# Counting edges later on TensorE, scaling four chunks early on ScalarE, storing earlier on VectorE, one-hot planes in runs of four

### What does this kernel compute?

```python
h = (x_flat @ W_gat).reshape(M, HEADS, NUM_EXPERTS)
e = leaky_relu(a_src[src] + a_dst[dst], negative_slope=0.2)
ee = exp(e - segment_max(e, dst)[dst])
alpha = ee / (segment_sum(ee, dst)[dst] + 1e-16)
agg = segment_sum(h[src] * alpha[:, :, None], dst).reshape(M, 16) + b_gat
scores = layernorm(agg, ln_gamma, ln_beta).reshape(M, HEADS, NUM_EXPERTS).mean(1)
topk_s, topk_i = top_k(scores, 2)
w = softmax(topk_s, axis=-1)
for ei in range(NUM_EXPERTS):
    g = where(topk_i == ei, w, 0.0).sum(-1)
    hh = gelu(x @ W1[ei] + b1[ei], approximate=False)
    out = out + g[..., None] * (hh @ W2[ei] + b2[ei])
# the kernel returns x + out, back in channel order
```

### What was edited?

Runs of four edges in place of two lie side by side in a one-hot plane, so a matmul of the count reads every fourth element instead of every second. `count_hot(0)` moves from the end of `experts(0)` into `experts(1)`, `count_hot(1)` from ahead of `experts(2)` into `experts(3)`, and `count_hot(2)` behind `experts(4)`. ScalarE's calls are put in another order and it scales four chunks (`EARLY`) alone in place of two. VectorE stores chunks 0 to 5 ahead of `ranks(2)` in place of behind `gates(2)`.

```diff
-RUN = 2
+RUN = 4
-EARLY = range(2)
+EARLY = range(4)
...
@@ TensorE
                     experts(0, 1)
-                    pe.wait_ge(s_small, SMALLS)
-                    mm(hist_ps, zero_b[:, :], zero_b[:, :], start=True, stop=False).then_inc(s_hist, 1)
-                    count_hot(0)
...
             pe.wait_ge(s_tn, J - 1)
-            experts(1)
+            experts(1, 0, 3)
+            pe.wait_ge(s_small, SMALLS)
+            mm(hist_ps, zero_b[:, :], zero_b[:, :], start=True, stop=False).then_inc(s_hist, 1)
+            count_hot(0)
+            experts(1, 3)
+            experts(2)
+            experts(3, 0, 2)
             count_hot(1)
-            experts(2)
-            experts(3, 0, 3)
+            experts(3, 2)
+            experts(4)
             count_hot(2)
-            experts(3, 3)
...
-            with pe.Fori(4, J) as j:
+            with pe.Fori(5, J) as j:
                 experts(j)
@@ ScalarE
             outputs(0)
             hidden(1, 1, EXPERTS)
+            hidden(2, 0, 1)
+            outputs(1)
+            hidden(2, 1, 2)
             relayout(0)
-            outputs(1)
-            weights(0)
-            hidden(2, 0, EXPERTS)
+            hidden(2, 2, EXPERTS)
             hidden(3, 0, 1)
             outputs(2)
-            hidden(3, 1, 3)
-            relayout(1)
-            weights(1)
-            hidden(3, 3, EXPERTS)
+            weights(0)
+            hidden(3, 1, EXPERTS)
             hidden(4, 0, 1)
-
             outputs(3)
             hidden(4, 1, 3)
+            relayout(1)
+            hidden(4, 3, EXPERTS)
+            outputs(4)
+            weights(1)
+            hidden(5, 0, 3)
             act.wait_ge(s_flag, 1)
...
             finish_exp(0)
-            hidden(4, 3, EXPERTS)
-            hidden(5, 0, 1)
-            outputs(4)
-            finish_gate(0)
-            hidden(5, 1, 2)
-            scale_early(0, 0)
-            hidden(5, 2, 3)
-            scale_early(0, 1)
             hidden(5, 3, EXPERTS)
-            scale_early(0, 2)
             hidden(6, 0, 1)
-            relayout(2)
             outputs(5)
             hidden(6, 1, 2)
+            finish_gate(0)
+            relayout(2)
+            hidden(6, 2, 3)
+            scale_early(0, 0)
+            hidden(6, 3, EXPERTS)
+            scale_early(0, 1)
             weights(2)
-            scale_early(0, 3)
-            hidden(6, 2, 3)
-            scale_early(1, 0)
-            hidden(6, 3, EXPERTS)
-            finish_exp(1)
             hidden(7, 0, 1)
             outputs(6)
+            scale_early(0, 2)
+            hidden(7, 1, 2)
+            scale_early(0, 3)
+            finish_exp(1)
+            hidden(7, 2, 3)
+            scale_early(1, 0)
+            hidden(7, 3, EXPERTS)
             scale_early(1, 1)
-            hidden(7, 1, 2)
             relayout_last(1)
+            outputs(7)
             finish_gate(1)
+            scale_early(1, 2)
             weights_last(1)
-            hidden(7, 2, 3)
-            scale_early(1, 2)
-            hidden(7, 3, EXPERTS)
             scale_early(1, 3)
-            outputs(7)
-            scale(2)
-            scale(3)
+            scale_early(2, 0)
+            scale_early(2, 1)
+            scale_early(2, 2)
+            scale_early(2, 3)
+            scale_early(3, 0)
             relayout_last(0)
+            scale_early(3, 1)
+            scale_early(3, 2)
             weights_last(0)
             finish_exp(2)
+            scale_early(3, 3)
             scale(4)
             scale(5)
             finish_gate(2)
@@ VectorE
             sums_last(1)
+            store(0)
+            store(1)
             dve.wait_ge(s_d, done[0])
             logits_last(0)
...
             shares(2)
+            store(2)
             sums_last(0)
...
+            store(3)
             scores(2)
+            store(4)
+            store(5)
             ranks(2)
             gates(2)
-            for j in range(2):
-                store(j)
             for j in LATE:
                 mix(j)
-            for j in range(2, J):
+            for j in LATE:
                 store(j)
```

### Where does the old version spend its time?

How to read it: one execution, slowest core, us unless ns; L and a number is a source line. 1 busy time by engine, 2 the same in 40 slices (tenths; PEclk the granted TensorE clock), 3 DMA queues, 4 the chain that set the end, 5 groups by cost and what they waited for, 6 DMA issues and landing times.

```text
span 394.6 us, 6690 instructions
## 1 busy us (share of the span) xinstructions
PE 344.5 (87%) x2034; PEld 231.9 (59%) x2034; DVE 317.3 (80%) x1377; ACT 227.3 (58%) x448; POOL 208.3 (53%) x243
## 2 busy tenths in 40 slices
PE   4989899999999999889089859999997988879926
PEld 2744455656556554448086656859574745549926
DVE  0599999999996999979938989997849068852985
ACT  4567677777777767452004614254567698678520
POOL 3213172727243512017778777777777777795020
PEclk9899999999999999999779969999999999969976
DMA  6940000000083000041111001100121011100014
GB/s 218 409 139 2 0 2 0 2 2 0 5 127 42 2 0 2 1 34 9 8 10 7 11 7 9 8 9 9 9 12 8 8 7 9 9 4 0 2 54 159
DMA packets 14522, 13.36 MB, mean 34 GB/s; under 512 B 8716, under 2 KB 12564, under 8 KB 14103
## 3 DMA queue, kind: packets, MB, share of 16 engines
q1 hardware_dynamic: 10390, 11.64, 10.8%
q0 software_dynamic: 4096, 1.32, 5.7%
HBM read 10.42 MB, written 2.52 MB: 33 GB/s over the span
## 4 chain that ended last, share of the span: by engine, by line
DVE 65%; PE 20%; issue 7%; ACT 4%; DMA 3%; POOL 0%; POOLq 0%; DVEq 0%; SPq 0%; ACTq 0%
DVE work L1329 8%; DVE work L1335 8%; DVE work L1172 6%; DVE work L1168 6%; DVE work L1110 6%; DVE work L1106 5%; PE bank L725 4%; PE bank L703 4%; PE bank L715 4%; PE bank L828 3%; DVE half_k L1106 2%; DVE work L1228 2%; DVE prod L1488 2%; DVE numb L1491 2%; DVE work L1361 1%
## 5 line engine op out<-in xcount | busy, mean ns | idle before, releaser
L596 POOL DMA_INDIRECT G<-feat_d,slot_s x128 | 133.6, 1044 | 46.5 <-issue 38.7
L950 ACT ACTIVATE hid<-bank,b_sb 128x512 f32<-128x512 f32 x64 | 42.7, 691 | 68.3 <-PE bank L703 68.2
L703 PE MATMUL bank<-xc,w_sb 128*128 128x512 f32 (+1 forms) x128 | 62.9, 618 | 9.6 <-ACT hid L950 9.6
L759 PE MATMUL bank<-work 128*128 128x512 f32 x128 | 66.4, 601 | 3.2 <-POOL work L537 1.6
L715 PEld LDWEIGHTS bank<-w_sb,hid 128*128 128x128 f32 x512 | 61.1, 194 | 10.6 <-issue 9.6
L715 PE MATMUL bank<-w_sb,hid 128*128 128x128 f32 x512 | 62.7, 278 | 0.0
L914 ACT ACTIVATE work<-bank 128x512 f32<-128x512 f32 x64 | 38.3, 601 | 19.1 <-PE bank L751 18.2
L725 PE MATMUL bank<-work 128*128 128x128 bf16 x396 | 27.6, 238 | 17.5 <-DVE work L1335 17.4
L703 PEld LDWEIGHTS bank<-xc,w_sb 128*128 128x128 f32 x128 | 21.9, 194 | 32.5 <-ACT hid L950 20.6
L1329 DVE TENSOR_SCALAR work<-both_b 128x264 bf16<-128x264 bf16 x192 | 33.2, 348 | 8.7 <-PE bank L725 7.8
L919 ACT ACTIVATE work<-work 128x512 f32<-128x512 f32 x64 | 40.1, 628 | 0.0
(11 more groups left out here) (227 smaller groups left out, 587.4 us busy)
## 6 DMA issues: line engine op xcount, KB each, us to landing
work<-in_L_ffn_edge_index SPq DMA_DIRECT2D x2, 2048.0 KB, 14.3
x_sb<-in_x SPq DMA_DIRECT2D x4, 512.0 KB, 15.1
G<-feat_d,slot_s POOLq DMA_INDIRECT x128, 2.8
out<-x_sb SPq DMA_DIRECT2D x8, 256.0 KB, 2.2
work<-cold_d SPq DMA_DIRECT2D x8, 192.0 KB, 4.7
w_sb<-in_L_ffn_W SPq DMA_DIRECT2D x1, 512.0 KB
w_sb<-in_L_ffn_W SPq DMA_DIRECT2D x2, 256.0 KB
feat_d<-F SPq DMA_DIRECT2D x1, 280.0 KB, 7.0
```

Source lines behind the costliest of these rows:

```text
L596: pool.indirect_dma_start(out=G[:, g * S + i, :], out_offset=None, in_=feat_d[:, :], in_offset=bass.IndirectOffsetOnAxis(ap=slot_s[:, g, i ...
L703: mm(bank[f][:, :], w1_sb[:, e, f * P:(f + 1) * P], xc[:, bass.ds(j * CH, CH)], start=True, stop=True).then_inc(s_hid, 1)
L759: mm(bank[B_OUT + k2 % 2][:, :], tT[:, b * MT + m2, :], sim2[:, (i - LAG) % 4, :], start=(m2 == 0), stop=(m2 == MT - 1)).then_inc(s_out, 1)
L950: A(hid[:, e % 2, f, :], bank[f][:, :], ACT.Gelu, bias=b1_sb[:, e, f:f + 1]).then_inc(s_gelu, 1)
```

### What were the times without the change?

| what | value |
|---|---|
| time, median of 3 | 397.92 us |
| profiled execution, own time | 396.34 us |
| its span | 394.6 us |
| TensorE (PE) busy | 344.5 us, 87% |
| VectorE (DVE) busy | 317.3 us, 80% |
| ScalarE (ACT) busy | 227.3 us, 58% |
| GpSimd (POOL) busy | 208.3 us, 53% |
| chain that ended last | DVE 65%, PE 20%, issue 7%, ACT 4%, DMA 3% |

### Faster or slower?

New time over old: 1.0106, so slower.

The changed kernel takes 401.37 us (median of 7 runs, 399.48 to 402.52) against 397.07 us for the kernel before in the same rounds (396.11 to 398.27). The ratio is 1.0106, with a 95% interval of 1.008 to 1.0133. The forecast was 390.1 us, between 386.0 and 395.0.

What follows compares the result with a forecast made beforehand. The end was held to be set by TensorE's experts and counts until about 356 us, then the last gathers, ScalarE's relayout and VectorE's chain to the gates. Sum: -9.5 + 2.7 - 1 = -7.8 us, so 390.1 us, range 386.0 to 395.0.

Steps and rivals of the forecast that it cites:

- the matmuls of the count as unchanged: On TensorE: the count's matmuls were taken to stay at 0.07 to 0.08 us each.
- the strongest way to the other side: On TensorE: reading every fourth element doubles 396 count matmuls, about +27 us, giving about 402 us; chance of slower 0.08.
- The holes on TensorE: Before the first two counts: experts fill 11.28 and 6.10 us idle, up to 17 us less, about 5 us taken back.
- The last relayout: On ScalarE after the experts: relayout near 352 us, when the gathered data has landed, about 9.5 us earlier.
- Stores in the last chain: On VectorE, relayout to gates: stores 2 to 5, four at 0.7 us, cost 2 to 3 us.
- the stores give nothing back in the tail: After the last gates: stores leaving the tail were hidden by waits for GpSimd and TensorE, so gain nothing.
- Planes and gathers: VectorE writes planes somewhat faster than 33.2 us for 192, off the last path; less disturbed gathers bring perhaps 1 us.

### Why was the prediction wrong?

**The main cause.** The count's matmuls read the one-hot planes of the moving operand (the high planes) at every fourth bf16 element, 8 bytes apart, in place of every second, and that doubles their time: 132 of them take 15.75 us where they take 7.73 us, that is 0.119 us against 0.059 us each at the full granted clock. Three counts are 24 us more. With the new order kept and all planes put back to runs of two, the kernel took 392.15 us (0.9817 of the time before); with only the moving operand's planes put back and the weights' left in fours, 388.24 us (0.9771), in place of 401.37 us (1.0106). With the moving operand's alone in fours, one run gave 402.06 us.

**The step that failed.** The prediction took the matmuls of the count as unchanged at 0.07 to 0.08 us. It named their doubling only as the strongest way to the other side: +27 us on TensorE and a time of 402 us, with a chance of 0.08 for slower. The measured outcome is that way: the count matmuls rose to 47.4 us, 19.8 us over the kernel before and 24.2 us over the 23.2 us that they take in the same order with runs of two. The +27 us was thus somewhat too high, and as the 402 us was not added up, its nearness to 401.37 us is in part luck. No row of the kernel before showed a read at that spacing, so nothing supported taking the count as unchanged, or so small a chance. The 0.07 to 0.08 us were themselves times at a lowered clock; the third count of the kernel before, at the full granted clock, took 0.059 us each (7.74 us for 132). The old order shows the cost bare: with runs of four as the only edit the kernel took 410.42 us, ratio 1.0354.

**How 24 us on TensorE became about 12 us.** Runs of four raise the ratio from 0.9817 to 1.0106 in the new order, by 0.029 or about 11.5 us. Some of the 24 us fell into time that TensorE spent idle anyhow. From 173 us to the end of the experts, with runs of two and then with runs of four:

```profile
core 0: us, PE busy (x) PEld busy (x) DVE busy (x) ACT busy (x) POOL busy (x), PEclk, DMA share, GB/s
173.00:340.08 167.08, 155.27 (x1087) 110.04 (x1087) 131.46 (x564) 88.51 (x142) 125.94 (x119) 0.95 0.14 9
173.00:350.74 177.74, 174.23 (x1076) 130.66 (x1077) 123.70 (x563) 86.79 (x141) 126.25 (x128) 0.98 0.14 9
```

TensorE is busy 19.0 us longer: 24 us of counts, less about 5 us on other work, while its mean granted clock was 0.98 and not 0.95 (3.3 us of them lie ahead of the first count, where the two executions already differed). It is idle 3.5 us in place of 11.8 us, since it waits less for ScalarE's Gelu. So the experts end 10.7 us later, ScalarE's last relayout comes 9.7 us later (363.33 against 353.61 us), and the profiled spans differ by 8.9 us (400.8 against 391.9 us). VectorE, which can't write the next planes before a count ends, waited 19.41 and 8.22 us for the first two counts, while with runs of two it waited 10.69 us for the first and not for the second; the flag that opens the first gates came at 303.99 us and not 287.85 us.

**The holes on TensorE.** The prediction said that experts put ahead of the counts fill TensorE's idle 11.28 and 6.10 us, and that the experts end near 343 us. With the new order alone both holes are gone and the experts end near 340 us. In the changed kernel they are gone too, but the slow counts take back most of what was won, and the experts end near 351 us, against 356 us before.

**The last relayout.** It was forecast near 352 us, once ScalarE is not late: the end of the experts near 343 us, seven scalings of 1.3 us, and the gathered data there just then. With the new order alone it ran at 353.61 us, released by the DMA. The mechanism was right, but the terms fit in part by luck: the experts ended 3 us earlier than forecast, and ScalarE then took 12.9 us and not 9 us to be free for the relayout (340.08 to 352.97 us). The sum left out the outputs of the last chunk, a table load and a wait for VectorE that stand there besides the seven scalings. In the changed kernel the same stretch took 12.6 us (350.74 to 363.33 us), behind experts that ended 7.7 us later than forecast, so ScalarE came late again.

**Stores in the last chain.** The prediction took 2 to 3 us for four stores of 0.7 us each. From the relayout to the last gates it took 23.6 us against 19.3 us, 4.3 us more. The four stores are about 2.7 us of work; the rest is mostly a wait that was left out, since the store of chunk 3 stood 2.36 us for its transposes. With all stores behind the last gates again, the stretch from the first logits fell from 22.8 to 18.4 us, and the ratio from 1.0106 to 1.0038. The term was mis-sized by about 1.6 us. That the stores give nothing back in the tail held: from the last gates to the end it was 13.9 us in the changed kernel (400.8 - 386.9) and 13.3 us with all stores behind the gates again (399.1 - 385.8).

**Planes and gathers.** The planes were forecast somewhat faster: 192 low planes went from 33.2 to 29.7 us. The gathers gained far more than the 1 us forecast. The last was issued at 341.0 us and not 348.35 us; this brought nothing, because ScalarE came to the relayout 22 us after that. With the new order and all planes in twos the last gather was issued at 350.92 us, and the relayout waited for it. In the fastest kernel, with weights in fours and the moving operand in twos, it was issued at 344.03 us in the execution of 386.55 us, and the relayout at 346.79 us waited 0.72 us for it; in that of 388.70 us the relayout came at 346.86 us without a wait.

**The rule on reading, beside the measurement.** The Trainium skill, Advanced Engine Details and Errata, section SBUF Cachelines, says that SBUF has lines of 16 bytes and that two hits on a line are enough for full performance. By that rule elements 8 bytes apart would have read at full speed. The measurement decides: for the weights the rule agrees nearly (8.02 against 7.73 us for 132 matmuls), for the moving operand it does not (15.56 us with it alone in fours).

### What carries over to other kernels?

When a layout is changed to please the engine that writes it, price the engine that reads it, operand by operand: here the same step from pairs to fours cost almost nothing on the weights and doubled the matmul on the moving operand. A new order and a new layout should be timed apart; here the order was worth -1.8% and the layout +2.9% on top of it, and together they hid a good change. Where an operation is moved into a chain that sets the end, count its waits as well as its work.

### What did the runs show of the hardware?

The slow count did not depend on TensorE's granted clock: with runs of four in the old order, 132 matmuls took 15.77 us in a stretch with a mean clock of 0.81 and 15.75 us at 1.00. The fast count does depend on it. The kernel before, in the stretches of its three counts, after 11.28 us idle, after 6.10 us idle and without idle time:

```profile
199.10:208.50 9.40, 9.40 (x133) 9.40 (x134) 1.63 (x8) 0.00 (x0) 6.96 (x9) 0.80 0.16 10
231.30:241.60 10.30, 10.30 (x133) 10.30 (x134) 9.22 (x17) 2.02 (x2) 7.90 (x8) 0.72 0.13 9
267.50:275.20 7.70, 7.70 (x133) 7.70 (x134) 5.13 (x9) 4.44 (x4) 5.87 (x7) 1.00 0.09 10
```

The mean clock is 0.80 and 0.72 in the first two, a mix of the levels 2.4 and 1.2 GHz, and 1.00 in the third. So closing the holes also brings 4.4 us on the counts themselves (9.50 + 10.41 + 7.74 against three times 7.73 us), which the prediction did not count.

The granted clock also differs between executions of one kernel in the same stretch. With the new order, weights in fours and the moving operand in twos, its mean from 173 to 190 us was 1.00 in one execution and 0.80 in another, and the first count began at 198.91 and 201.82 us. A few us of spread between executions, and between single profiles of different kernels, come in there.

How planes are written changes the gathers beside them. The kernel before, then the changed kernel, both during the low planes of round 0:

```profile
179.83 1.11 POOL L596 DMA_INDIRECT G<-feat_d,slot_s  x1 [0.30 <-issue]
181.24 1.11 POOL L596 DMA_INDIRECT G<-feat_d,slot_s  x1 [0.30 <-issue]
```

```profile
179.69 0.94 POOL L596 DMA_INDIRECT G<-feat_d,slot_s  x1 [0.30 <-issue]
180.94 0.94 POOL L596 DMA_INDIRECT G<-feat_d,slot_s  x1 [0.30 <-issue]
```

Beside planes in pairs a gather comes every 1.41 us, beside planes in fours every 1.25 us. Why fours disturb GpSimd less was not tried.
